# A four-layer graph network: the edge pass with edges on the partitions from the projection on

**Trace summary.** The page is one execution under the profiler, slowest core; times in us unless marked ns, Lnnn a source line. Parts: engine busy times, 40 slices in busy tenths (PEclk is TensorE's granted clock), DMA queues, the critical chain, the costliest instruction groups (busy, mean ns, idle before and its releaser), DMA issues. The chain is left out here.

```text
span 9826.6 us, 161870 instructions
## 1 busy us (share of the span) xinstructions
PE 5302.4 (54%) x26904; PEld 4018.3 (41%) x26905; DVE 4795.0 (49%) x16746; ACT 3534.9 (36%) x9747; POOL 4792.3 (49%) x5341
## 2 busy tenths in 40 slices
PE   4555551254765567345555566745574445445455
PEld 2222220154764456233333355645413335444444
DVE  6555556555545568222222235943488834334344
ACT  2333333400440038211111145732357744444323
POOL 2555551455235532544444311256448866666565
PEclk8777775556885679677777799976785566666667
DMA  0000005543754369222222246944465534344455
GB/s 22 21 21 21 22 21 155 168 115 106 219 172 113 108 212 336 81 55 56 57 57 57 62 136 205 317 143 125 137 232 171 171 108 129 118 120 128 131 169 171
DMA packets 905188, 1220.99 MB, mean 124 GB/s; under 512 B 201617, under 2 KB 518612, under 8 KB 905062
## 3 DMA queue, kind: packets, MB, share of 16 engines
q1 hardware_dynamic: 583430, 674.26, 22.2%
q0 software_dynamic: 204128, 479.18, 16.1%
q10 hardware_dynamic: 117504, 66.35, 2.3%
HBM read 715.24 MB, written 504.56 MB: 124 GB/s over the span
## 5 line engine op out<-in xcount | busy, mean ns | idle before, releaser
L1271 POOL DMA_INDIRECT ring<-table,staged x1568 | 1570.7, 1002 | 862.4 <-issue 430.1
L1347 PE MATMUL ps<-ring,hot 128*128 x6272 | 1295.3, 380 | 1220.9 <-DVE hot L1310 552.0
L1347 PEld LDWEIGHTS ps<-ring,hot 128*128 128x128 f32 x6272 | 1159.8, 280 | 1356.8 <-issue 1354.7
L1106 PE MATMUL ps<-ring,hot 128*128 x3136 | 740.4, 409 | 909.0 <-issue 315.5
L1047 POOL DMA_INDIRECT ring<-table,staged x784 | 749.4, 956 | 624.9 <-PE ps L1106 394.9
L1106 PEld LDWEIGHTS ps<-ring,hot 128*128 128x128 f32 x3136 | 637.2, 296 | 1012.6 <-issue 1007.6
L1310 DVE TENSOR_TENSOR hot<-iota,rel_dst 128x512 f32<-128x512 f32 x588 | 407.7, 693 | 1077.1 <-ACT ps L1364 419.9
L1087 DVE SCALAR_TENSOR_TENSOR acc<-acc,keep_now,ps 128x128 f32<-128x128 f32 x1568 | 537.3, 343 | 447.4 <-remote 186.6
L482 DVE CUSTOM_DVE_ANT_0 products<-onehot_tile,ps 128x392 bf16<-128x392 bf16 x784 | 419.9, 559 | 631.6 <-remote 452.1
L603 POOL DMA_INDIRECT rec_src<-staged_src,place x392 | 376.8, 961 | 587.4 <-DVE place L504 443.7
L544 ACT ACTIVATE lane_hot<-lane_hot,ew_part 128x128 bf16<-128x128 bf16 x1176 | 385.5, 391 | 748.5 <-DVE lane_hot L468 529.2
(11 more groups left out here) (404 smaller groups left out, 12916.0 us busy)
## 6 DMA issues: line engine op xcount, KB each, us to landing
seed<-table SPq DMA_DIRECT2D x392, 256.0 KB
h<-table SPq DMA_DIRECT2D x294, 256.0 KB
table<-out POOLq DMA_DIRECT2D x294, 256.0 KB
x<-x SPq DMA_DIRECT2D x196, 256.0 KB
agg<-acc SPq DMA_DIRECT2D x784, 64.0 KB
agg<-acc ACTq DMA_DIRECT2D x784, 64.0 KB
agg<-agg SPq DMA_DIRECT2D x196, 256.0 KB
residual<-y POOLq DMA_DIRECT2D x196, 256.0 KB
```

The lines of the kernel that those rows point to most:

```text
L1106: pe.matmul(k.ps[:, q, 0:cols], hot[:, q, :], ring[:, bass.ds(places[q], cols)], start=True, stop=True).then_inc(s.step_done.sem, 1)
L1271: pool.indirect_dma_start(ring[:, q * D:(q + 1) * D], None, table, bass.IndirectOffsetOnAxis(ap=staged[:, b, q:q + 1], axis=0)).then_inc(k ...
L1347: pe.matmul(flat[:, bass.ds(banks[q], D)], hot[:, region * REGION + q, :], ring[:, bass.ds(slots[q], D)], start=False, stop=True, skip_gro ...
```

**Timings so far.**

- time, median of three runs: 7960.28 us (7957.03 to 7961.65)
- span of the profiled execution: 9826.6 us
- mean granted TensorE clock: 0.719 of full speed
- busy in the span: TensorE, VectorE, ScalarE, GpSimd: 54%, 49%, 36%, 49%

**Reference program.**

```python
def _L1_gnn_ref(x, edge_index, edge_attr, Wf, bf, Wq, Wk, Wa, Wu, bu):
    src, tgt = edge_index[0], edge_index[1]
    ni, nj = x[src], x[tgt]
    mask = (edge_attr[:, 0:1] < 8).astype(x.dtype)
    fcat = jnp.concatenate([ni, nj, ni - nj, edge_attr[:, :65]], axis=1)
    f = jax.nn.elu(fcat @ Wf + bf) * mask
    q = ni @ Wq
    k = f @ Wk
    a = jnp.tanh(q * k * 128 ** (-0.5) @ Wa)
    numerator = jnp.exp(a)
    a_sum = jax.ops.segment_sum(a, src, num_segments=50000)
    denominator = jnp.exp(a_sum)[src]
    z = numerator / denominator * f
    aggr = jax.ops.segment_sum(z, src, num_segments=50000)
    return (x + aggr) @ Wu + bu
```

**Patch.** The edge record gets a column of ones, and the bias of the projection becomes one more row of the edge weight. Query, score and key weights are multiplied once, ahead of the passes, into one 128x128 matrix that stands beside the source weight in `w_src`. The projection then takes the transposed inputs as the stationary operand, one tile at a time, and its output has the edges on the partitions: the pre-activation and, beside it, the query's 128 columns. The score is a product and a row sum on VectorE. The rows stored are not multiplied by the update weight; the attention pass adds them to the node rows before its own product. GpSimd's staging moves from the second to the last group of a round, behind the wait for that slot.

```diff
-KEYS = 3
+KEYS = 4
...
+    k.w_src = sb("w_src", [P, 2, P])
...
+                dve.memset(rec["src"][:, :, 3], 1.0)
...
+                for n, m in enumerate((k.w["q"], k.w["k"])):
+                    mm = pe.transpose(k.ps[:, 5, n * P:(n + 1) * P], m[:, :], k.ident[:, :])
...
+                pe.matmul(k.ps[:, 6, 0:P], query_t[:, :], key_t[:, :], start=True, stop=True).then_inc(score_done, 1)
...
@@ attention_pass
             def turn(t):
                 b = t.b
-                landed(pe, t)
+                pe.wait_ge(s.second_add.sem, t.done)
...
-            def weigh(t):
+            def gathered(t):
                 landed(dve, t)
-                ins = dve.tensor_tensor(xb[:, t.r], ab[:, t.r], xb[:, t.r], ALU.add)
-                ins.then_inc(s.second_add.sem, 1)
+                dve.tensor_tensor(hb[:, t.r], ab[:, t.r], hb[:, t.r], ALU.add).then_inc(s.second_add.sem, 1)
...
-            by_groups(k, dve, (3, lambda t: norm.inverse_root(dve, t)), (1, bias), (3, scale), (0, weigh),
+            by_groups(k, dve, (3, lambda t: norm.inverse_root(dve, t)), (1, bias), (3, scale), (0, gathered),
...
@@ edge_pass: GpSimd
-                            if r == 1:
-
-                                pool.wait_ge(s.in_t.sem, k.top + it * RING)
-                                pool.sem_inc(k.pool_pass, 1)
-                                stage(it + 1, 1 - b)
 
                             pool.wait_ge(s.in_t.sem, it * RING + (k.top + r + 1 - RING))
                             pool.sem_inc(k.pool_pass, 1)
+                            if r == RING - 1:
+
+                                stage(it + 1, 1 - b)
...
@@ edge_pass: TensorE
                 def project(t):
                     pe.wait_ge(s.in_copied.sem, t.done)
-                    pe.wait_ge(s.q_ready.sem, t.prior)
-                    pe.matmul(ps[:, B_Q, :], k.w["q"][:, :], ni_t[:, t.r, :], start=True,
-                              stop=True).then_inc(s.h_t.sem, 1)
                     pe.wait_ge(s.nj_copied.sem, t.done)
                     pe.wait_ge(s.ea_copied.sem, t.done)
-                    pe.wait_ge(s.f_ready.sem, t.prior)
-                    pe.matmul(ps[:, B_PRE, :], k.w["ni"][:, :], ni_t[:, t.r, :], start=True, stop=False)
-                    pe.matmul(ps[:, B_PRE, :], k.w["nj"][:, :], nj_t[:, t.r, :], start=False, stop=False)
-                    pe.matmul(ps[:, B_PRE, :], k.w["ea"][0:EF, :], ea_t[0:EF, t.r, :], start=False,
-                              stop=True).then_inc(s.mm_done.sem, 1)
-
-                def key(t):
...
-                def score(t):
...
-                        mm = pe.matmul(ps[:, B_G, cut], f_t[:, t.r, cut], k.w["u"][:, :], start=True, stop=True)
-                    mm.then_inc(s.g_ready.sem, 1)
-                by_groups(k, pe, (3, score), (2, key), (1, project), (0, turn))
+                    pe.wait_ge(s.prod_ready.sem, t.free)
+                    for q in range(GT):
+                        cut = slice(q * P, (q + 1) * P)
+                        bank_, first = B_OUT + 2 * t.b + q // 2, (q % 2) * 2 * D
+                        pe.matmul(ps[:, bank_, first:first + 2 * D], ni_t[:, t.b, cut],
+                                  k.w_src.rearrange("p w d -> p (w d)"), start=True, stop=False)
+                        pe.matmul(ps[:, bank_, first:first + D], nj_t[:, t.b, cut], k.w["nj"][:, :],
+                                  start=False, stop=False)
+                        mm = pe.matmul(ps[:, bank_, first:first + D], ea_t[0:EF + 1, t.b, cut],
+                                       k.w["ea"][0:EF + 1, :], start=False, stop=True)
+                    mm.then_inc(s.mm_done.sem, 1)
+                by_groups(k, pe, (1, project), (0, turn))
...
@@ edge_pass: ScalarE
+                def exponential(t):
                     act.wait_ge(s.mm_done.sem, t.done)
+                    act.wait_ge(s.u_ready.sem, t.free)
+                    act.activation(work[:, t.b], outputs(t.b)[0], ACT.Exp).then_inc(s.exp_ready.sem, 1)
...
-                by_groups(k, act, (3, scores), (1, exponentials), (0, copy))
+                by_groups(k, act, (1, exponential), (0, copy), (2, scores))
...
@@ edge_pass: VectorE
                 def features(t):
-
+                    f = zb[:, t.r, :, 0:D]
                     dve.wait_ge(s.exp_ready.sem, t.done)
-                    dve.tensor_scalar(m1[:, t.b, :], ex[:, t.b, :], 1.0, -1.0, ALU.min, ALU.add
+                    dve.tensor_scalar(work[:, t.b], work[:, t.b], 1.0, -1.0, ALU.min, ALU.add
                                       ).then_inc(s.m1_ready.sem, 1)
                     dve.wait_ge(s.m1_ready.sem, t.done)
-                    dve.scalar_tensor_tensor(f_t[:, t.r, :], ps[:, B_PRE, :], k.bf[:, 0:1], m1[:, t.b, :], ALU.add,
-                                             ALU.max).then_inc(s.f_ready.sem, 1)
+                    dve.tensor_tensor(f, outputs(t.b)[0], work[:, t.b], ALU.max).then_inc(s.f_ready.sem, 1)
+                    dve.wait_ge(s.f_ready.sem, t.done)
+                    dve.tensor_tensor(work[:, t.b], f, outputs(t.b)[1], ALU.mult).then_inc(s.prod_ready.sem, 1)
+                    dve.wait_ge(s.prod_ready.sem, t.done)
+                    dve.tensor_reduce(u[:, t.r, :], work[:, t.b], AX.X, ALU.add).then_inc(s.u_ready.sem, 1)
+                    dve.wait_ge(s.u_ready.sem, t.done)
+                    dve.tensor_tensor(um[:, t.r, :], u[:, t.r, :], mask[:, t.r, :], ALU.mult
+                                      ).then_inc(s.um_ready.sem, 1)
...
-                by_groups(k, dve, (3, masked), (2, product), (3, results), (1, features), (0, copy))
+                by_groups(k, dve, (1, features), (0, copy), (2, results))
```

More of the change, by code:

```diff
@@ L185, in setup @@
     k.wf_diff = sb("wf_diff", [P, P])
+    k.w_src = sb("w_src", [P, 2, P])
     k.wa = sb("w_a", [P, 1])
-    k.bf = sb("b_f", [P, 1])
     k.b = {n: sb("b_" + n, [P, GT, D]) for n in
@@ L248, in constants_and_loads @@
              (k.w["ni"][:, :], wf[0:P, :]), (k.w["nj"][:, :], wf[P:2 * P, :]),
-             (k.wf_diff[:, :], wf[2 * P:3 * P, :]), (k.w["ea"][0:EF, :], wf[3 * P:3 * P + EF, :]),
+             (k.wf_diff[:, :], wf[2 * P:3 * P, :]), (k.w["ea"][1:EF + 1, :], wf[3 * P:3 * P + EF, :]),
              (k.w["q"][:, :], ins["L1_gnn_Wq"]), (k.w["k"][:, :], ins["L1_gnn_Wk"]),
@@ L253, in constants_and_loads @@
              (k.w["g2"][:, :], ins["L3_gnn_W"][2]), (k.wa[:, :], ins["L1_gnn_Wa"]),
-             (k.bf[:, :], ins["L1_gnn_bf"].rearrange("(d a) -> d a", a=1)),
+             (k.w["ea"][0:1, :], ins["L1_gnn_bf"].rearrange("(a d) -> a d", a=1)),
              (k.bn_rows[:, 0, :], ins["L2_gnn_bn_gamma"].rearrange("(a d) -> a d", a=1)),
@@ L1172, in fold_layers @@
         turned = sb("turned", [P, 4, P])
+        query_t, key_t = sb("query_t", [P, P]), sb("key_t", [P, P])
         two = sb("w_two", [P, P])
-        turns_done, turns_copied, two_done, two_copied, rows_done, rows_copied = (
+        turns_done, turns_copied, two_done, two_copied, rows_done, rows_copied, key_scaled, keys_copied, score_done = (
             ctx.enter_context(nc.semaphore(n)) for n in
-            ("turns_done", "turns_copied", "two_done", "two_copied", "rows_done", "rows_copied"))
+            ("turns_done", "turns_copied", "two_done", "two_copied", "rows_done", "rows_copied", "key_scaled",
+             "keys_copied", "score_done"))
         with nc.Block() as block:
@@ L1185, in _ @@
                           ).then_inc(two_done, 1)
+                pe.wait_ge(keys_copied, 1)
+                pe.matmul(k.ps[:, 6, 0:P], query_t[:, :], key_t[:, :], start=True, stop=True).then_inc(score_done, 1)
                 pe.wait_ge(two_copied, 1)
@@ L1196, in _ @@
                 dve.tensor_copy(turned[:, :, :], bank(k, 0)).then_inc(turns_copied, 1)
+                dve.tensor_scalar(key_t[:, :], k.ps[:, 5, P:2 * P], k.wa[:, 0:1], float(D) ** -0.5, ALU.mult,
+                                  ALU.mult).then_inc(key_scaled, 1)
+                dve.wait_ge(key_scaled, 1)
+                dve.tensor_copy(query_t[:, :], k.ps[:, 5, 0:P]).then_inc(keys_copied, 1)
+                dve.tensor_copy(k.w_src[:, 0, :], k.w["ni"][:, :])
                 dve.wait_ge(two_done, 1)
                 dve.tensor_copy(two[:, :], k.ps[:, 1, 0:P]).then_inc(two_copied, 1)
+                dve.wait_ge(score_done, 1)
+                dve.tensor_copy(k.w_src[:, 1, :], k.ps[:, 6, 0:P])
                 dve.wait_ge(rows_done, 1)
@@ L2042, in total @@
                 dve.wait_ge(s.mm_read.sem, t.done)
-                dve.wait_ge(s.second_add.sem, t.done)
                 dve.tensor_tensor(yb[:, t.r], yb[:, t.r], xb[:, t.r], ALU.add).then_inc(s.x_ready.sem, 1)
@@ L2330, in edge_pass @@
     nc, s = k.nc, k.s
-    scale = float(D) ** -0.5
     turns = GROUPS // RING
-    used = (s.in_t, s.in_copied, s.nj_copied, s.ea_copied, s.h_t, s.mm_done, s.k_ready, s.g_ready, s.u_ready,
-            s.q_ready, s.exp_ready, s.a_ready, s.w_ready, s.wz_ready, s.mask_ready, s.m1_ready, s.f_ready,
```

(42 more changed lines are left out.)

**Estimate beforehand.** The prediction took GpSimd's gathers, 980 us, to bound the edge pass. Edge pass 0 to -15 us, attention pass +15 us and folding the weights +3 us were summed to about +8 us: 7968 us, range 7760 to 8010 us.

**After the run.** The kernel now needs 0.88% more time.

The kernel after takes 8031.2 us (8026.15 to 8043.11) against 7960.1 us: ratio 1.0088, 95% interval 1.0075 to 1.01, so it is slower by some 71 us. Its profiled execution spans 8031.1 us, as long as the timed ones.

What follows compares the result with a forecast made beforehand.

Steps and rivals of the forecast that it cites:

- GpSimd's gathers bound the edge pass: Edge pass: 98 groups of gathers at about 10.0 us each on GpSimd make 980 us, which the change does not shorten.
- key, query, score and update products leave TensorE for nothing: Edge pass: taking these products off TensorE shortens none of the 980 us of gathers; expected 0 to -15 us there.
- The long wait of GpSimd for TensorE: Edge pass: the profiled 503.9 us wait comes mostly from the profiled execution and costs almost nothing in timed runs.
- strongest way to the other side: Edge pass: wait real at half size, 14 rounds give back some 20 us each, near 7690 us; faster by over 0.2%: 0.36.
- The staging of indices: Edge pass: the change lets GpSimd's staging wait six groups later, which shortens none of the 980 us of gathers.
- The attention pass pays: Attention pass: transposes now wait for VectorE's addition, which stands behind the previous group's bias add; +15 us.
- The ring: Attention pass: add, transposes, normed product, update product, bias add, with hand-overs some 4.25 us against about 4.1 a group; +15 us.
- Products at 1.06 us each: Attention pass: the normed product and the update product on TensorE were each priced at about 1.06 us a group.
- Folding the weights: Start of the kernel: multiplying the weights together ahead of the passes adds about 3 us.

**Why the prediction was wrong.**

The prediction said 7968 us, within 7760 to 8010; measured were 8031 us against 7960 us before. The middles of its terms add up to +10.5 us and not to the +8 us it gave, which matters little beside +71 us.

- *GpSimd's gathers bound the edge pass, about 980 us; key, query, score and update products leave TensorE for nothing.* Right. The gathers took 991.0 us with the old edge pass and 993.9 us with the new one, while TensorE's busy time in it fell from 845 to 637 us. With the old attention pass put back, the changed kernel took 7955.9 us against 7961.2 us, a ratio whose interval (0.9986 to 1.0005) holds 1.
- *The long wait of GpSimd for TensorE, 503.9 us in 1200 us of the profile before, belongs to that profiled execution.* Right. Profiled again within a kernel that spans 8032.1 us, the same edge pass has 1.2 us of it in all. The hint was that the profiled execution spanned 9826.6 us against 7960.28 us timed; the prediction gave the other reading, a gain to 7690 us, as its strongest way to the other side, and there was no such gain. The staging of indices moved five groups later, from the second to the last of seven, and not six as the prediction has it; with so little wait nothing hangs on it.
- *The attention pass pays, through a ring of dependencies from the addition over TensorE's products and the bias add to the next addition.* The right place and the right mechanism: with the new order of this pass alone, the kernel before took 8031.6 us against 7961.2 us; moving the addition ahead of the bias add in the changed kernel, with no other edit, took 62 us off the pass.
- *The ring costs 4.25 us against 4.1 us a group, 98 x 0.15 = +15 us.* This is the step that failed. The pass grew by 78 us, from 396.3 us (changed kernel with the old order put back) to 474.6 us between the first and the last addition. The sum took every group for the same, with double buffers and the full clock. In most of a round of seven the intervals are indeed 4.05 to 4.45 us. But a pair of buffers chosen by r % 2, with r the group's place in the round of seven, gives the last and the first group of a round the same buffer. There the copy of the normed rows waits for the previous group's normed product, the product with the next layer's weight (interval 5.12 instead of 4.02 us), and, one group later, the normed product waits for ScalarE's copy of the previous product, which stands behind the copy of the transposed rows (6.92 instead of 4.20 us). With the old order TensorE's transposes did not wait for the addition, and the wait for ScalarE's copy, 15.1 us in 12 rounds with either order, cost little; with the ring it delays the next addition. Two such intervals in 13 rounds make 50 of the 78 us, and the rest is spread over the start (the first seven intervals take 36.6 instead of 27.1 us; while the granted clock is 0.50 there, each turn of the ring takes 5.24 us or more) and the other groups. ScalarE's two copies of 0.58 and 0.59 us, which the ring of the prediction left out, are links of it at that place: with the finished product copied first, the longest interval fell to 4.90 us and the kernel took 7995.4 us.
- *Products at 1.06 us each.* In a long interval they took 2.04 and 1.58 us: TensorE had worked 0.66 us of 2.6 us, and then the granted clock was 0.54. With four transposes of the identity per group added in front of TensorE's wait for the addition, the mean clock of the pass rose from 0.87 to 0.96 and the pass fell by 22.5 us, so part of the 78 us is the clock's, brought on by the waits.
- *Folding the weights, +3 us at the start.* Not settled: the first gather came at 3192.5 to 3202.4 us in the profiles of five kernels that fold, and at 3188.2 us in the one profile without folding that is not disturbed. With the old attention pass put back the changed kernel shows no loss.

The main cause of the measured outcome: the new order in the attention pass, where TensorE's transposes wait for VectorE's addition, which itself waits behind the bias add; +78 us in this pass, +71 us in the kernel, and 8031.6 us for the kernel before with this part of the change alone. Left open: how much of the 78 us is the clock's, beyond the 22.5 us that the added transposes gave back. Moving the addition first leaves the pass 16 us longer than the old order; some 12 of these lie in one interval of the round, 5.37 instead of 4.33 us, and TensorE's wait for ScalarE's copy is still there.

**What to carry to other kernels.**

An operation moved from beside a chain into it can close a ring of dependencies: look for the ring that goes through an engine's fixed order of work, and count the copies between the engines as links. Then price the ring in its worst group, not in the usual one; pair buffers under a round of odd length lose their second buffer once a round, and a ring makes that wait count. Work taken off an engine that waits for gathers gave no time back here, and a wait read from a profile whose span is nearly a quarter longer than the timed runs may belong to the profile.

**What the hardware showed that was not expected.**

Adding matmuls made a pass faster: some 400 transposes more on TensorE (2682 against 2279 recorded matmuls) raised the mean granted clock from 0.87 to 0.96 and took 22.5 us off the pass. And one profiled execution ran 9826.6 us where others of nearly the same code ran 7963 to 8032 us, with TensorE's instructions microseconds apart while gathers were issued; what slowed it is not known.
